# First layer of the FFN, router-weight spreading and state product in 64- and 32-column pieces, score tiles in pairs

## The edit

The first layer (l1) and the spreading of the router's weights (c_weights) issue each 128-column matmul as two of 64 columns, for output partitions 0 to 63 and 64 to 127, with the same moving data. The product with the state, 64 columns before, becomes two of 32. For the second half's score tiles 2 to 7, two tiles are issued together: their matmuls, which read different 32-row groups of the array and write different PSUM banks, alternate, and the waits for both banks stand ahead of the first. Order and waits are otherwise the same.

```diff
--- before.py
+++ after.py
@@ -367,6 +367,12 @@
         def _(pe):
             def mm(o, lhsT, rhs, start=True, stop=True):
                 return nc.tensor.matmul(o, lhsT, rhs, start=start, stop=stop, skip_group_check=True)
+
+            def by_column_halves(bank, cols, lhsT, rhs, start=True, stop=True):
+
+                for k in range(2):
+                    i = mm(PS[64 * k:64 * k + 64, bank, cols], lhsT[:, 64 * k:64 * k + 64], rhs, start, stop)
+                return i
 
             def keep_warm(bank, n, width=128, start=False, end=512):
 
@@ -597,11 +603,27 @@
                 if n >= len(score_ring(h)):
                     pe.wait_ge(*score_read(h, n - len(score_ring(h))))
                 for a in range(2):
-                    chunk = slice((2 * b + a) * CH, (2 * b + a + 1) * CH)
                     for g in range(2):
-                        i = mm(PS[:, score_bank(h, n), (2 * a + g) * CH:(2 * a + g + 1) * CH],
-                               qk[32 * j:32 * j + 32, h, 2 + g, chunk], qk[32 * j:32 * j + 32, h, g, chunk])
+                        i = score_block(h, n, a, g)
                 i.then_inc(s(f"scores{h}"), 1)
+
+            def score_block(h, n, a, g):
+                b, j = n // 4, n % 4
+                chunk = slice((2 * b + a) * CH, (2 * b + a + 1) * CH)
+                return mm(PS[:, score_bank(h, n), (2 * a + g) * CH:(2 * a + g + 1) * CH],
+                          qk[32 * j:32 * j + 32, h, 2 + g, chunk], qk[32 * j:32 * j + 32, h, g, chunk])
+
+            def b_score_pair(h, n):
+
+                for k in (n, n + 1):
+                    if k >= len(score_ring(h)):
+                        pe.wait_ge(*score_read(h, k - len(score_ring(h))))
+                for a in range(2):
+                    for g in range(2):
+                        for k in (n, n + 1):
+                            i = score_block(h, k, a, g)
+                            if a and g:
+                                i.then_inc(s(f"scores{h}"), 1)
 
             def b_outputs(h, b, part=slice(0, 4)):
 
@@ -617,7 +639,9 @@
                     if j == order[-1]:
 
                         pe.wait_ge(s("sbd_ready"), h + 1)
-                        mm(PS[64:128, B_OUT, cols], sbd[:, h, b, :], qdec[:, h, b, :], start=False, stop=False)
+                        for g in range(2):
+                            mm(PS[64 + 32 * g:96 + 32 * g, B_OUT, cols], sbd[:, h, b, 32 * g:32 * g + 32], qdec[:, h, b, :],
+                               start=False, stop=False)
 
                     pe.wait_ge(*masked(h, 4 * b + j))
                     for a in range(2):
@@ -670,7 +694,8 @@
                 elif pr >= 2:
                     pe.wait_ge(s(f"m_loaded1{pr - 2}"), 1)
                 for c2 in range(C2):
-                    i = mm(PS[:, weight_bank(h, pr), c2 * P:(c2 + 1) * P], pick[:, pr, c2, :, :], mT[:, h, :])
+                    i = by_column_halves(weight_bank(h, pr), slice(c2 * P, (c2 + 1) * P),
+                                         pick[:, pr, c2, :, :].rearrange("p k d -> p (k d)"), mT[:, h, :])
                 i.then_inc(s("mb_mm"), 1)
 
             def l1(h, t):
@@ -684,8 +709,9 @@
                     pe.wait_ge(s("gelu_done"), i - 1)
                 if t == 0:
                     pe.wait_ge(s("xs2_lo"), parts_done(h))
-                mm(PS[:, l1_bank(t), :], w1_hi[:, t, :], xs2[:, h, :], stop=False)
-                mm(PS[:, l1_bank(t), :], w1_lo[:, t, :], xs2[:, h, :], start=False).then_inc(s("l1_done"), 1)
+                by_column_halves(l1_bank(t), slice(0, QT), w1_hi[:, t, :], xs2[:, h, :], stop=False)
+                by_column_halves(l1_bank(t), slice(0, QT), w1_lo[:, t, :], xs2[:, h, :], start=False
+                                 ).then_inc(s("l1_done"), 1)
 
             def l2(h, u):
 
@@ -779,9 +805,9 @@
             before_l1 = {8: [lambda: b_outputs(1, 1)], 10: [lambda: b_project(1)], 14: [lambda: c_transposes(1)],
                          16: [lambda: c_router(1)]}
             before_l2 = {
-                0: [lambda: b_scores(1, 2), lambda: b_scores(1, 3)],
-                1: [lambda: b_scores(1, 4), lambda: b_scores(1, 5)],
-                2: [lambda: b_scores(1, 6), lambda: b_scores(1, 7), lambda: b_outputs(1, 0)],
+                0: [lambda: b_score_pair(1, 2)],
+                1: [lambda: b_score_pair(1, 4)],
+                2: [lambda: b_score_pair(1, 6), lambda: b_outputs(1, 0)],
                 3: [lambda: c_mask_transpose(0)],
                 4: [lambda: c_weights(0, 0)],
                 5: [lambda: c_weights(0, 1)],
```

## What the kernel has to compute

```python
h = tok_tower(x)                       # embedding, local MLP, 3 message rounds, layernorm, head -> 64 channels
h = h + lightning_attn(layernorm(h))   # 8 heads of 8, chunks of 128
h = h + ffn(layernorm(h))

# lightning_attn, per chunk
scores = einsum('bhcd,bhed->bhce', qi, ki) * mask
intra  = einsum('bhce,bhed->bhcd', scores, vi)
inter  = einsum('bhcd,bhde->bhce', qi * q_dec, S)
S      = blk * S + einsum('bhcd,bhce->bhde', ki * k_dec, vi)

# ffn: one shared expert and 8 routed ones, the best 2 of 8 weighted
shared = gelu(x @ W1s + b1s) @ W2s + b2s
rw = softmax(x @ Wr); topw, topi = top_k(rw, 2); topw = topw / sum(topw)
mask = sum(one_hot(topi, 8) * topw[..., None], axis=-2)
priv = einsum('bsef,efd->bsed', gelu(einsum('bsd,edf->bsef', x, W1p) + b1p), W2p) + b2p
out  = shared + einsum('bsed,bse->bsd', priv, mask)
```

## The kernel as it stood

| what | value |
|---|---|
| time, median of 3 | 120.7 us (120.49 to 121.01) |
| the profiled execution's own time on the slowest core (span) | 119.3 us |
| spans of the other cores in that execution | 116.7 to 118.4 us |
| TensorE matmul busy | 105.2 us (88%) |
| TensorE weight load busy | 57.7 us (48%) |
| VectorE, ScalarE, GpSimd busy | 70.8, 69.2, 40.0 us |
| first layer: 36 high, 36 low matmuls, busy | 13.8, 13.6 us |
| second layer: 72 matmul records, busy | 19.4 us |
| spreading of the router's weights: 32 matmuls, busy | 2.9 us |
| score tiles from 55 us on: 36 matmul records, busy | 2.4 us |

### One profiled run, no edit

How to read it: one execution, slowest core, us unless ns; L and a number is a source line. 1 busy time by engine, 2 the same in 40 slices (tenths; PEclk the granted TensorE clock), 3 DMA queues, 4 the chain that set the end, 5 groups by cost and what they waited for, 6 DMA issues and landing times.

```text
span 119.3 us, 2759 instructions; the slowest of 8 cores (116.7 to 119.3 us)
## 1 busy us (share of the span) xinstructions
PE 105.2 (88%) x800; PEld 57.7 (48%) x800; DVE 70.8 (59%) x221; ACT 69.2 (58%) x168; POOL 40.0 (34%) x51
## 2 busy tenths in 40 slices
PE   3959987997888798869996999997999999699992
PEld 1428867776786543444643543443434222144371
DVE  1566074086542537968849689961956598465341
ACT  4298666458675575755076776424777675446500
POOL 7441700100101072466206104700480499507500
PEclk9999999999999999985599999999999999999999
DMA  1993089940000000000000000000000000000011
GB/s 30 243 296 160 0 245 197 199 124 0 0 0 5 0 0 0 0 0 8 0 8 3 0 0 0 5 0 3 5 0 0 0 0 0 3 0 5 0 44 44
DMA packets 1758, 4.86 MB, mean 41 GB/s; under 512 B 208, under 2 KB 848, under 8 KB 1616
## 3 DMA queue, kind: packets, MB, share of 16 engines
q1 hardware_dynamic: 1744, 4.69, 15.1%
HBM read 4.43 MB, written 0.26 MB: 39 GB/s over the span
## 4 chain that ended last, share of the span: by engine, by line
PE 60%; DVE 15%; issue 9%; ACT 6%; POOL 3%; DMA 3%; DVEq 1%; ACTq 0%; POOLq 0%
PE PS L369 58%; DMA words_sb<-in_words 3%; DVE pre L1127 2%; ACT hT L812 1%; ACT square L812 1%; DVE mtok L1297 1%; DVE rw L1290 1%; PE PS L645 1%; DVE m L1295 1%; DVE rw L1288 1%; ACT gu L812 1%; POOL rstd_u L1416 1%; POOL rstd_c L1416 1%; DVE rmax L1284 1%; POOL rstd_t L1416 1%
## 5 line engine op out<-in xcount | busy, mean ns | idle before, releaser
L812 ACT ACTIVATE gring<-PS,sm 128x512 f32<-128x512 f32 x36 | 22.9, 684 | 11.7 <-PE PS L369 11.5
L369 PE MATMUL PS<-gring,w_sb 128*64 128x512 f32 x72 | 19.4, 617 | 0.6 <-DVE yacc L1316 0.6
L369 PE MATMUL PS<-idle 128*128 128x128 f16 (+2 forms) x84 | 13.2, 294 | 1.9 <-DVE idle L1051 1.9
L369 PE MATMUL PS<-xs,w_hi 128*128 128x512 f16 x36 | 13.8, 383 | 0.0
L369 PE MATMUL PS<-xs,w_lo 128*128 128x512 f16 x36 | 13.6, 379 | 0.0
L369 PEld LDWEIGHTS PS<-xs,w_hi 128*128 128x128 f16 x36 | 3.5, 96 | 12.5 <-issue 10.2
L369 PEld LDWEIGHTS PS<-idle 128*128 128x128 f16 x84 | 6.7, 103 | 5.5 <-issue 4.3
L1416 POOL TENSOR_TENSOR rstd_u<-ve_u,minus_half 128x1 f32<-128x1 f32 x3 | 1.7, 552 | 22.6 <-ACT square L812 22.6
L1227 DVE TENSOR_TENSOR probs<-PS,decay 128x512 f32<-128x512 f32 x12 | 7.9, 682 | 1.4 <-PE PS L369 1.3
L1465 POOL TENSOR_TENSOR probs<-probs,decay 128x512 f32<-128x512 f32 x4 | 5.1, 1269 | 8.9 <-ACT probs L812 8.9
L369 PE MATMUL PS<-probs,vx 128*32 128x128 f32 x128 | 7.1, 350 | 0.0
(11 more groups left out here) (200 smaller groups left out, 237.2 us busy)
## 6 DMA issues: line engine op xcount, KB each, us to landing
w_raw<-in_w SPq DMA_DIRECT2D x2, 576.0 KB, 9.2
w_sb<-in_w SPq DMA_DIRECT2D x1, 576.0 KB, 12.5
tw<-in_towerw SPq DMA_DIRECT2D x1, 544.0 KB, 6.5
ids_sb<-in_ids SPq DMA_DIRECT2D x1, 512.0 KB, 7.9
wa<-in_attnw SPq DMA_DIRECT2D x1, 470.0 KB, 5.5
words_sb<-in_words SPq DMA_DIRECT2D x1, 320.0 KB, 3.2
tw<-in_towerw SPq DMA_DIRECT2D x1, 256.0 KB, 5.4
sm<-in_small SPq DMA_DIRECT2D x1, 251.5 KB, 3.5
```

The costliest lines, as they stand in the source:

```text
L369: return nc.tensor.matmul(o, lhsT, rhs, start=start, stop=stop, skip_group_check=True)
L812: return nc.scalar.activation(o, i, f, **kw)
```

## On the chip

Slower: a run takes 1.0% more time than it did.

The changed kernel takes 121.96 us (121.83 to 122.13, 4 runs), the kernel before 120.86 us beside it. The ratio of times is 1.0103, 95% interval 1.0071 to 1.0135: slower by about 1%, where 118.4 us was forecast. One of the four executions of the kernel before took 129.81 us, in a slow state that comes whatever the kernel, so the ratio goes by the other three, whose median is 120.70 us.

The account below looks back on a forecast made before the run. From about 67 us TensorE was taken to bound the kernel. Savings of 0.4, 0.2, 0.8, nothing until 103 us, and 0.9 us sum to 2.3 us, giving 118.4 us, range 116.7 to 120.6 us.

Parts of the forecast that it names:

- The price of the switches: Each of the 18 rounds: no more switching around the narrow second layer saves 0.15 to 0.20 us, taken as 0.17.
- Pieces cost no streaming: First layer: two 64-column pieces overlap, so they should cost no more streaming than the whole matmul.
- The way to a slower kernel that the forecast had named: Second pieces start 0.04 us late: 72 first-layer matmuls cost 2.9 us, switches stay, about 122.5 us; slower had chance 0.12.
- Score tiles in pairs: Second half's score tiles, within the first five rounds: overlap in pairs gives 0.2 us.
- the forecast had 0.6 us: First five rounds, tied to VectorE: half the round savings, 0.4 us, and 0.2 us from overlapping score tiles.
- 0.8 us for the rounds up to 95 us: The four or five rounds to 95 us, after the first five, give 0.8 us.
- a longer idle of TensorE before yacc costs nothing: Rounds from 95 until 103 us give nothing, because VectorE's chain ends at yacc there.
- the 0.9 us forecast: The last five rounds, behind yacc, give 0.9 us.

Follow-up runs that it names:

- both edits together: The changed kernel with matmuls on zeros in TensorE's gap before yacc and GpSimd's first two weighings held back: 118.71 us, ratio 0.9793 to the kernel before.

## Review

### Why the prediction was wrong

The forecast was 118.4 us, by 2.3 us saved on TensorE; the kernel took 121.96 us against 120.86 us. Two things took the saving away: faster rounds made a VectorE operation wait for a GpSimd one, which is the main cause (2.0 us), and a longer idle time of TensorE was followed by a fall of its clock (about 1.5% of the time).

**The price of the switches: right in kind, too small.** The forecast took 0.17 us per round for the end of the switches between full width and 64 columns. It was 0.25 us: the second layer starts 0.22 instead of 0.31 us after the last first-layer matmul and holds TensorE 0.85 instead of 1.01 us. What the forecast left out is that the change also makes switches, where full-width work stayed in a round: from the last first-layer pair to the router's full-width products it is 0.34 us (67.54 to 67.88 us), and was 0.21 us.

**Pieces cost no streaming: right.** Pairs of 64-column pieces start every 0.21 to 0.22 us, as whole matmuls did. The way to a slower kernel that the forecast had named, 0.04 us more for each of 72 first-layer matmuls, did not happen. The kernel became slower in a way that the forecast didn't name. The Trainium skill, "TensorE: Matmul & The Clock Gate", section "The mechanism" in its part on packing, has matmuls in different parts of the array start 4 ns apart; the trace agrees in that the record of two pieces lasts 0.38 us, as that of one whole matmul did.

**Score tiles in pairs: missed, small.** The forecast put 0.2 us on overlap between two score tiles whose matmuls alternate. Two tiles took 0.40 us from first start to last end before (the group at 72.84 us) and 0.40 us after (at 72.86 us), and since a pair waits for both banks, TensorE stood idle for 0.29 us before the first pair. In its place the narrow state product gave 0.28 us per chunk: the group of output products goes from 1.51 to 1.23 us. From the first rounds to the first half's router weights the kernel gained 0.39 us where the forecast had 0.6 us.

**The step that failed for the most part: 0.8 us for the rounds up to 95 us.** The forecast let TensorE's savings there arrive in full, as TensorE carried the chain. Instead this stretch holds the main cause of the loss. The faster rounds bring ScalarE's copies of the spread router weights forward, GpSimd then multiplies two experts' outputs by their weights without a pause between, and VectorE's last normalization of the second half's rows waits out the second of these multiplications. The four normalizations took 3.07 us instead of 1.94 us, and TensorE stood idle for 0.5 and 0.95 us before the rows' transposes. The stretch from the first half's router weights to the second layer behind VectorE's addition yacc grew from 21.92 to 22.86 us. With GpSimd's two multiplications held back until the normalizations were done, nothing else changed, it took 21.08 us, which is 0.84 us less than before, about the 0.8 us of the forecast; the kernel took 118.94 us, 0.9775 (0.9712 to 0.9838) of the kernel before. That run had fewer falls of the clock too. With TensorE's idle time before yacc filled in both, so that no profiled core had a late fall, the same edit took the kernel from 120.74 to 118.71 us. So the main cause is this meeting of VectorE and GpSimd: 1.8 us of the chain, 2.0 us of the time.

**The other failed step: a longer idle of TensorE before yacc costs nothing.** The forecast saw rightly that VectorE's chain of router steps, which ends at yacc, would absorb the rounds between 95 and 103 us, and wrongly took that as a gain of zero. TensorE's idle there grew from 0.43 + 0.55 to 1.62 + 0.51 us on the slowest cores, and behind it the granted clock fell from 2.4 to 1.2 GHz on six of eight cores, on none before. On cores without the fall the rest took 13.59 us, 0.67 us less than before, not far from the 0.9 us forecast; on the slowest core, with the fall, it took 14.90 us: 1.31 us lost. With the gap filled by eight matmuls on zeros, no profiled core had the fall, and the kernel took 120.74 us, 0.9955 (0.9916 to 0.9995) of the kernel before.

**The sum, slowest core against slowest core.** From the first FFN matmuls to the first half's router weights −0.39 us, from there to the second layer behind yacc +0.94 us, from there to the end +0.64 us, and 0.08 us ahead: 1.27 us, which is the difference of the spans (120.6 and 119.3 us). With both causes taken away the kernel took 118.71 us, 0.9793 (0.9718 to 0.9869) of the kernel before, and cores that held full clock throughout were 2.05 us ahead of it (114.92 and 116.97 us). So 1.7 to 2.05 us of the forecast's 2.3 us was in the change, and was lost behind it. The lower end is an estimate: the kernel before, which was not run with the multiplications held back, could gain up to 0.3 us by that alone, since one of its normalizations also meets one: TensorE was at the rows' four transposes for 0.86 us there, and for 0.56 us with the multiplications held back.

**What stays open.** A long gap is no sure cause of the fall. With the multiplications held back the gap was as long, and two of eight cores fell; at full width with a gap of 2.5 + 0.4 us, two of the four cores that had come to it at full clock fell, with 0.87 + 0.55 us none of eight. So the fall doesn't need narrow matmuls, and filling the gap ends it; what decides on a given core was not found. As both edits together gave 118.71 us, no better than the later multiplications alone, the two losses don't simply add.

### What to carry to other kernels

Work of TensorE that alternates between full width and 64 columns pays at each switch, 0.09 us in and 0.16 us out here; issuing the full-width part as two 64-column pieces side by side removes it at no cost in streaming, as long as no other full-width work is left between. Before making the engine on the chain faster, look at what its results release: follow the earlier transfers on the other engines for a VectorE operation that had just slipped in ahead of a long GpSimd operation, and order the two by a wait if it had: here the wait alone was worth 2.0 us. Where a faster TensorE only waits longer for another engine, compare the granted clock behind the wait on all cores, and fill the idle time with matmuls on unused data if it falls.

### What the runs showed of the hardware

- A short VectorE operation of 0.30 us (128x64 f32) takes 1.17 us or more when it meets a 1.27 us GpSimd multiplication; with the multiplications held back the chain was 1.8 us shorter.
- A fall of the granted clock to 0.50 behind a TensorE gap of 2.13 us came on six of eight cores in one kernel and on two of eight in another with the same gap. A fall from 104.9 to 108.2 us cost 1.3 us on the core that had it.
- The profile also showed 0.81 for the granted clock, on six cores in one kernel, for 5 to 15 us. First-layer pairs started every 0.26 us there, between the 0.22 us at 1.00 and the 0.42 us at 0.50. The Trainium skill, "TensorE: Matmul & The Clock Gate", section "Seeing it yourself", states such a third level, 13/16 of 2.4 GHz (81.2%), as a peak-current limit that takes a whole die. The trace agrees in the level. That it takes a whole die fits cores 4 to 7 and not cores 0 to 3, of which only 2 and 3 stood at 0.81; there the measurement decides.
- Two score tiles in turn on two 32-row groups of the array, into two banks, took 0.40 us for eight f16 matmuls of 128 columns, as one tile after the other did.
